# Cross-attention: when the three parts of the keys are made, and in which order they are sent

## The chip, the cores and the metric

One NeuronCore of a Trainium2 chip runs the whole program in one launch. The metric is the device time of one execution in microseconds (us), the median of several runs. The core's engines run side by side and meet at semaphores: TensorE (PE in the profile; its weight loads PEld), VectorE (DVE), ScalarE (ACT), GpSimd (POOL) and SyncE (SP), which here only issues DMA transfers. TensorE's clock has two levels, 1.2 and 2.4 GHz; the profile shows the granted clock as 0.50 and 1.00.

## The reference, cut to what matters

x is 8 batches of 256 rows of 256, and six sub-layers follow one another, each as x = x + f(layernorm(x)). The second one is a cross-attention with 16 heads of 16 columns, in which the causal mask puts 0, not minus infinity, on the scores:

```python
qh, kh, vh = (proj(q, wq), proj(k, wk), proj(v, wv))     # (b, 16, 256, 16)
scores = jnp.einsum('bhqd,bhkd->bhqk', qh, kh) * scale
scores = jnp.where(tril, scores, 0.0)
attn = jax.nn.softmax(scores, axis=-1)
out = jnp.einsum('bhqk,bhkd->bhqd', attn, vh)
# q is layernorm(x); k and v are the context
```

The others are two linear attentions, a low-rank feed-forward, a gated attention and a mixture of experts.

## The kernel before

Each sub-layer is a stage: a function that returns one program per engine, and the engines run the stages' programs one behind the other. The cross-attention (`cross_attention`) is a pipeline written out by hand. Its time is cut into slots; slot n (0 to 15) of step b is head n of batch b, and every engine has its own list of what it does in which slot (`tensor`, `scalar`, `vector`, `gpsimd`). Within an engine the order of the list is the order of execution, and an engine that waits holds up all that is behind it in its list.

q and k are float32, but the score products run in bfloat16. So each is split into three bfloat16 parts that add up to it, and a head's product becomes one matmul over 6 x 16 = 96 rows: six pairs of a part of q and a part of k stand under one another. The pairing is `Q_PART = (0, 0, 0, 1, 1, 2)` and `K_PART = (0, 1, 2, 0, 1, 0)`. For batch b+3 the keys are made in step b like this: PE projects k in slot 6 (L972, `project_k`); ACT writes part 1 in slot 6 (`part_1`, L1133); DVE subtracts it from k and leaves the rest in float32 in slot 7 (`rest`, L1227); ACT writes part 2 in slot 12 (`part_2`, L1137); POOL subtracts that and writes part 3 in slot 12 (`part_3`, L1328). Queries go the same way from x: PE turns the normalised x (L353) in slot 9, ACT copies it in slot 10 (`copy_x`, L1142), PE projects q in slot 12 (L985), ACT and DVE make parts 1 and 2 in slots 12 to 14, POOL part 3 in slot 15.

The parts lie by columns of the projection over 128 partitions; the score matmuls want a batch's six pairs under one another. So SP sends twelve transfers a batch (`stack`, L949), each 128 KB from SBUF to SBUF, six for k (`stack_k`) and six for q (`stack_q`), in the order of batches, keys first. `stack_k` waits for the last part of k (L952) before its first transfer. The stacked arrays have four places (`RING`), and the parts two. All twelve count on one semaphore per place, and PE waits for all of them before a batch's first score product (`scores`, L1044 and L1045), which comes 22 slots ahead of the batch's own step: batch b+3's in slot 10 of step b+1. The first two batches' keys and queries are made at the end of the stage before (the `lead_` functions), with the same helpers.

From the scores DVE takes each row's maximum (L1264, L1266). In slot 9 it splits a batch's maxima into three parts as well (`split_maxima`, L1278 to L1288, eight operations of 128 x 16, each pair waiting for the pair before). PE turns these in slot 11 (`turn_m`, L995), ACT copies them (L1150), and POOL sends them under the queries (`send_m`, L1336, in slot 10 of its list). Then in the batch's own step PE computes the scores a second time, transposed and less the maximum (`scores_T`, L1056 to L1061), ACT the exponential (L1166), PE the product with v (L1077). POOL divides and adds the result to x in slot 13 (`add_y`, L1343 and L1349). The scores have three PSUM banks, the transposed ones two: a product waits for the maximum of three heads ago, or the exponential of two heads ago.

Of the kernel before, what the change touches and what calls it, by code (L numbers as in the profile page):

```python
# [23 lines left out]
NB, S, D = 8, 256, 256  # L24
# [13 lines left out]
def wait(eng, sem, value):  # L38

    if not (isinstance(value, int) and value <= 0):  # L40
        eng.wait_ge(sem, value)
# [35 lines left out]
def wait_once(eng, b, sem, value):  # L77

    if isinstance(b, int) and b == 0:
        eng.wait_ge(sem, value)  # L80
# [56 lines left out]
class Core:  # L137
# [15 lines left out]
    def sem(self, name):  # L153

        s = (self.stage_sems or self.ctx).enter_context(self.nc.semaphore(name))
        if self.stage_sems is not None:
            self.given.append(s)
        return s
# [16 lines left out]
def batch_of(x, b):  # L175

    return x[:, bass.ds(b * NT, NT)] if not isinstance(b, int) else x[:, b * NT:(b + 1) * NT]


def tile_of(x, b, t):  # L180
    return x[:, bass.ds(b * NT + t, 1)] if not isinstance(b, int) else x[:, b * NT + t:b * NT + t + 1]


class LayerNorm:
# [58 lines left out]
    def normalise(self, dve, x, s_turned):  # L243


        def phase(b, par):
            if self.is_done(b):
                return
            dve.wait_ge(self.s_rstd, b + 1)
            wait(dve, s_turned, b - 1)  # L250
            for t in range(NT):
                ins = dve.tensor_scalar(self.xn[:, par, t, :], tile_of(x, b, t), self.mv[:, par, t, 0:1],  # L252
                                        self.rstd[:, par, t:t + 1], ALU.subtract, ALU.mult)
            ins.then_inc(self.s_xn, 1)
        return phase
# [600 lines left out]
def cross_attention(c, x, w):  # L856
# [14 lines left out]
    LED_K, LED_Q, LED_V = 2, 2, 1  # L871
# [23 lines left out]
    qp, kp = c.take([P, 2, 3, NC * S], BF16), c.take([P, 2, 3, NC * S], BF16)  # L895
    qr, kr = c.take([P, NC * S]), c.take([P, NC * S])
# [13 lines left out]
    s_qr, s_kr = sem("qr"), sem("kr")  # L910
    s_q2, s_k2 = sem("q2"), sem("k2")
    s_qp, s_kp = sem("qp"), sem("kp")
# [22 lines left out]
    def slots():  # L935
        for at in range(FIRST, LAST):
            yield at, at // H, at % H

    def stacked(b):
        return 16 * N_DMA * (b // RING + 1)  # L940

    def present(b):
        return 0 <= b < NB

    def stack(sp, b, dst, src, part_of, s_part):
        for r, part in enumerate(part_of):
            sp.wait_ge(s_part[part], b + 1)
            wait(sp, s_st, (b - RING + 1) * H)
            sp.dma_start(dst[r * HD:(r + 1) * HD, b % RING], src[:, b % 2, part, :]).then_inc(s_stack[b % RING], 16)  # L949

    def stack_k(sp, b):
        sp.wait_ge(s_kp, b + 1)  # L952
        stack(sp, b, k6, kp, K_PART, (s_k1, s_k2, s_kp))

    def stack_q(sp, b):
        stack(sp, b, q6, qp, Q_PART, (s_q1, s_q2, s_qp))
# [173 lines left out]
    def part_1(act, b, bank, parts, s_in, s_out):  # L1130
        act.wait_ge(s_in, b + 1)
        wait(act, s_stack[(b - 2) % RING], stacked(b - 2))
        act.activation(parts[:, b % 2, 0, :], bank[:, :], ACT.Copy).then_inc(s_out, 1)  # L1133

    def part_2(act, b, res, parts, s_in, s_out):
        act.wait_ge(s_in, b + 1)
        act.activation(parts[:, b % 2, 1, :], res[:, :], ACT.Copy).then_inc(s_out, 1)  # L1137

    def copy_x(act, b, bank):
        act.wait_ge(s_xT, b + 1)  # L1140
        wait(act, s_q, b)
        act.activation(xnT[:, :, :].rearrange("p a b -> p (a b)"), bank[:, :], ACT.Copy).then_inc(s_xnT, 1)  # L1142

    def scalar(act):
        normalise = ln.scalar(act, x, s_xT)

        def copy_m(b):
            act.wait_ge(s_mT, b + 1)
            wait(act, s_mland, 48 * b)
            act.activation(m_rows[0:3 * H, :], bank_a[0:3 * H, 0:P].bitcast(BF16), ACT.Copy).then_inc(s_mrow, 1)  # L1150
            wait(act, s_sum[1], b - 1)
            act.activation(em[:, b % 2], mx[:, b % 2], ACT.Exp, scale=-SCALE).then_inc(s_em, 1)

        def copy_v(b):
            act.wait_ge(s_v, b + 1)
            wait_once(act, b, s_init, 1 + RING)
            wait(act, s_pv, 4 * (b - 1))
            wait(act, s_suf, b - 1)
            act.activation(v32[:, b % 2, :, :, 0:HD], bank_a[:, :].rearrange("p (t h d) -> p t h d", t=NT, h=H),
                           ACT.Copy).then_inc(s_v32, 1)  # L1160

        def exps(b, n):
            i = b * H + n
            act.wait_ge(s_st, i + 1)
            wait(act, s_pv, i // 4 - 1)
            act.activation(pt[:, n % PT_RING, :], b_st[i % 2][:, 0:3 * P], ACT.Exp, scale=SCALE).then_inc(s_exp, 1)  # L1166

        def copy_o(b, half):
            act.wait_ge(s_pv, b * 4 + 2 * half + 2)
            wait(act, s_on[1], b)  # L1170
            bank = (bank_c, bank_b)[half]
            act.activation(oT[:, half:half + 3:2, :], bank[:, :].rearrange("p (a s) -> p a s", a=2),
                           ACT.Copy).then_inc(s_ot[half], 1)

        part_1(act, 1, bank_a, qp, s_q, s_q1)
        part_2(act, 1, qr, qp, s_qr, s_q2)
        copy_v(0)
        for at, b, n in slots():
            if present(b):
                exps(b, n)  # L1180
            if n == 3 and present(b - 1):
                copy_o(b - 1, 1)
            if n == 3 and LED_V <= b + 1 < NB:
                copy_v(b + 1)
            if n == 6 and LED_K <= b + 3 < NB:
                part_1(act, b + 3, bank_a, kp, s_k, s_k1)
            if n == 7 and LED_K <= b + 3 < NB:
                normalise(b + 3, (b + 3) % 2)
            if n == 10 and LED_K <= b + 3 < NB:
                copy_x(act, b + 3, bank_a)  # L1190
            if n == 11 and present(b + 1):
                copy_m(b + 1)
            if n == 12 and LED_K <= b + 3 < NB:
                part_2(act, b + 3, kr, kp, s_kr, s_k2)
            if n == 12 and LED_Q <= b + 3 < NB:
                part_1(act, b + 3, bank_a, qp, s_q, s_q1)
            if n == 14 and LED_Q <= b + 3 < NB:
                part_2(act, b + 3, qr, qp, s_qr, s_q2)
            if n == 15 and present(b):
                copy_o(b, 0)  # L1200
# [124 lines left out]
    def part_3(pool, b, res, parts, s_in, s_out):  # L1325
        pool.wait_ge(s_in, b + 1)
        wait(pool, s_stack[(b - 2) % RING], stacked(b - 2))
        pool.tensor_tensor(parts[:, b % 2, 2, :], res[:, :], parts[:, b % 2, 1, :], ALU.subtract).then_inc(s_out, 1)  # L1328

    def gpsimd(pool):  # L1330
        norm = ln.gpsimd(pool)

        def send_m(b):
            pool.wait_ge(s_mrow, b + 1)
            for k in range(3):
                pool.dma_start(q6[ROWS + k:ROWS + k + 1, b % RING], m_rows[k * H:(k + 1) * H, :]).then_inc(s_mland, 16)  # L1336

        def add_y(b):
            pool.wait_ge(s_rden, b + 1)
            wait(pool, s_add, b)  # L1340
            for t in range(NT):
                pool.wait_ge(s_sum[t], b + 1)
                ins = pool.tensor_tensor(y[:, t, :].rearrange("p (h d) -> p h d", d=HD),  # L1343
                                         later[:, b % 2, t, :].rearrange("p (h d) -> p h d", d=HD),
                                         rden[:, t, :].unsqueeze(2).broadcast_to([P, H, HD]), ALU.mult)
            ins.then_inc(s_y, 1)
            pool.wait_ge(s_y, b + 1)
            xb = batch_of(x, b)
            pool.tensor_tensor(xb, xb, y[:, :, :], ALU.add).then_inc(s_add, 1)  # L1349

        part_3(pool, 1, qr, qp, s_q2, s_qp)
        for at, b, n in slots():
            if n == 5 and b == NB:
                norm_ahead(c, pool, x)()
            if n == 6 and LED_K <= b + 3 < NB:
                norm(b + 3, (b + 3) % 2)
            if n == 10 and present(b + 1):
                send_m(b + 1)
            if n == 12 and LED_K <= b + 3 < NB:
                part_3(pool, b + 3, kr, kp, s_k2, s_kp)  # L1360
            if n == 13 and present(b - 1):
                add_y(b - 1)
            if n == 15 and LED_Q <= b + 3 < NB:
                part_3(pool, b + 3, qr, qp, s_q2, s_qp)
# [1284 lines left out]
```

## Time and profile before

| | us |
|---|---|
| median of 3 runs (807.75 to 814.95) | 808.17 |
| the profiled execution's own time | 803.78 |
| its span, first to last instruction | 801.9 |
| PE busy in the span | 644.1 (80%) |
| DVE, ACT, POOL busy in the span | 482.2, 349.9, 284.8 |
| mean granted clock of TensorE | 0.91 |

The cross-attention's score products begin at 138.3 us and its last exponential ends at 310.9. Times below are from the start of the span. In a timeline a row reads: start, length, engine, line, operation, what it writes and reads, shape, count of merged instructions, and in brackets the idle time before it and what ended that. "work" is the one region of SBUF that holds all of a stage's tiles, so names don't tell tiles apart; lines do.

### The profile page before, as it was taken

The numbers are of one execution on the slowest core, as the hardware profiler recorded it, in microseconds if no ns is written. First come the engines' busy times: TensorE is split into PE (matmuls) and PEld (weight loads), VectorE is DVE, ScalarE is ACT, GpSimd is POOL, SyncE is SP. The second block draws the span as 40 slices with busy tenths as digits, with TensorE's granted clock in tenths as the row PEclk, the third lists the DMA queues.
The fourth block names the chain that finished last, engine by engine and source line by source line (L and its number), as shares of the span: only waits on it lengthen the run. The fifth ranks groups of instructions, "written<-read, shape, count | busy, mean of one in ns | idle before, by whom it ended". The sixth has DMA issues, their size and how long they took to land.

```text
span 801.9 us, 16243 instructions
## 1 busy us (share of the span) xinstructions
PE 644.1 (80%) x4845; PEld 503.9 (63%) x4846; DVE 482.2 (60%) x1632; ACT 349.9 (44%) x874; POOL 284.8 (36%) x371
## 2 busy tenths in 40 slices
PE   4869896799999897997978776638279999999950
PEld 2547674476777574665755544418268999999950
DVE  3777884766677653544774467774754555555527
ACT  1334344265566465653226676635004434334320
POOL 4471213222333233321114023354013555555535
PEclk9998999699999999999999999975558999999985
DMA  9500009666676600600000000008901221221227
GB/s 274 116 0 2 0 1 107 73 77 65 82 80 81 81 5 4 260 0 11 24 20 2 1 2 1 1 1 275 376 28 53 68 62 60 64 62 59 62 61 262
DMA packets 52637, 57.43 MB, mean 72 GB/s; under 512 B 10105, under 2 KB 46398, under 8 KB 52448
## 3 DMA queue, kind: packets, MB, share of 16 engines
q1 hardware_dynamic: 45312, 44.28, 26.3%
q0 software_dynamic: 5088, 10.30, 4.4%
q10 hardware_dynamic: 2176, 2.10, 0.7%
q8 instruction: 30, 0.49, 0.3%
q14 instruction: 31, 0.25, 0.1%
HBM read 34.44 MB, written 10.09 MB: 56 GB/s over the span
## 4 chain that ended last, share of the span: by engine, by line
PE 45%; DVE 11%; issue 8%; DMA 7%; POOL 5%; SPq 4%; ACT 2%; POOLq 1%; DVEq 0%; ACTq 0%
PE bank L2310 10%; PE bank L2320 10%; DMA work<-work 6%; SPq L949 4%; POOL work L2107 3%; PE bank L1077 2%; PE bank L1846 2%; DVE work L2024 2%; PE bank L1453 2%; PE bank L2288 2%; PE bank L2265 2%; PE bank L1463 1%; PE bank L353 1%; PE bank L2300 1%; PE bank L1444 1%
## 5 line engine op out<-in xcount | busy, mean ns | idle before, releaser
L2367 ACT ACTIVATE work<-bank,early 128x128 f32<-128x128 f32 x180 | 51.5, 369 | 94.8 <-PE bank L2310 94.8
L2310 PE MATMUL bank<-early 128*128 128x128 f32 x720 | 89.2, 278 | 0.0
L2320 PE MATMUL bank<-work 128*128 x360 | 85.1, 380 | 0.7 <-ACT work L2367 0.7
L2310 PEld LDWEIGHTS bank<-early 128*128 128x128 f32 x720 | 85.5, 195 | 0.1
L1166 ACT ACTIVATE work<-bank 128x384 f32<-128x384 f32 x128 | 59.5, 490 | 41.5 <-PE bank L1061 40.9
L2531 POOL DMA_INDIRECT results<-work x45 | 50.5, 1123 | 63.5 <-DVE work L2495 63.5
L2320 PEld LDWEIGHTS bank<-work 128*128 128x128 f32 x360 | 65.0, 190 | 8.0 <-issue 0.9
L2522 POOL DMA_INDIRECT early<-normalised,work x45 | 44.4, 987 | 59.9 <-DVE work L2476 40.0
L1264 DVE CUSTOM_DVE_ANT_0 work<-bank,causal 128x128 f32<-128x128 f32 x128 | 36.5, 285 | 46.9 <-PE bank L1045 42.3
L1944 ACT ACTIVATE work<-bank,work 128x256 f32<-128x256 f32 (+1 forms) x128 | 43.4, 422 | 25.8 <-PE bank L1838 25.8
L1266 DVE CUSTOM_DVE_ANT_0 work<-bank,causal 128x256 f32<-128x256 f32 x128 | 53.7, 420 | 0.2 <-issue 0.2
L353 PE MATMUL bank<-ident,work 128*128 128x128 f32 x224 | 36.9, 291 | 18.5 <-DVE work L252 7.3
L271 POOL TENSOR_TENSOR work<-work,minus_half 128x2 f32<-128x2 f32 x26 | 18.4, 708 | 90.8 <-DVE work L240 90.8
L2482 DVE COPY early<-work 128x1024 f32 x45 | 31.4, 699 | 30.5 <-PE bank L2310 19.0
L1846 PE MATMUL bank<-work,early 32*128 32x256 f32 (+1 forms) x256 | 29.5, 347 | 23.3 <-DVE work L2024 22.4
L2107 POOL TENSOR_TENSOR work<-work,minus_half 128x16 f32<-128x16 f32 x8 | 23.3, 2918 | 67.1 <-DVE work L2051 67.1
L2490 DVE TENSOR_TENSOR early<-bank,early 128x256 f32<-128x256 f32 x45 | 19.1, 424 | 45.8 <-PE bank L2320 45.8
L353 PEld LDWEIGHTS bank<-ident,work 128*128 128x128 f32 x224 | 26.5, 148 | 26.8 <-issue 19.7
L1846 PEld LDWEIGHTS bank<-work,early 32*128 32x128 f32 x256 | 21.8, 184 | 32.9 <-DVE work L2024 30.8
L2024 DVE SCALAR_TENSOR_TENSOR work<-bank,work 128x384 f32<-128x384 f32 x64 | 32.6, 551 | 15.5 <-PE bank L1846 15.2
L233 DVE BATCH_NORM_STATS2 work<-x 128x6 f32<-128x256 f32 (+1 forms) x96 | 35.6, 413 | 9.6 <-DMA x<-in_x 6.1
L1336 POOL DMA_DIRECT2D work<-work x24 | 12.7, 533 | 78.7 <-ACT work L1150 78.7
(325 smaller groups left out, 1620.8 us busy)
## 6 DMA issues: line engine op xcount, KB each, us to landing
work<-work SPq DMA_DIRECT2D x96, 128.0 KB, 6.3
work<-in_L_ffn_w SPq DMA_DIRECT2D x2, 3584.0 KB, 30.7
work<-in_L_ffn_w SPq DMA_DIRECT2D x1, 5120.0 KB, 17.3
work<-results SPq DMA_DIRECT2D x16, 256.0 KB, 5.7
early<-in_ctx_T SPq DMA_DIRECT2D x2, 1024.0 KB, 11.1
work<-in_L_ffn_w SPq DMA_DIRECT2D x1, 2048.0 KB, 10.9
normalised<-early ACTq DMA_DIRECT2D x8, 256.0 KB, 7.0
out<-x SPq DMA_DIRECT2D x8, 256.0 KB, 2.2
```

The lines of the kernel that those rows point to most:

```text
L353: ins = pe.transpose(bank[:, c * S + t * P:c * S + (t + 1) * P], src[:, t, c * P:(c + 1) * P], ident[:, :])
L1166: act.activation(pt[:, n % PT_RING, :], b_st[i % 2][:, 0:3 * P], ACT.Exp, scale=SCALE).then_inc(s_exp, 1)
L1266: dve.tensor_tensor_reduce(out=junk[:, i % 2, P:3 * P], in0=bank[:, P:3 * P], in1=c.causal[:, P:3 * P], scale=1.0, scalar=NEG, op0=ALU.mul ...
L1846: ins = pe.matmul(b_qk[j][:, t * S:t * S + S - t * P], k, q, start=True, stop=True)
L1944: ins = act.activation(slot[:, cols], bank[:, cols], ACT.Exp, bias=bias)
L2024: dve.scalar_tensor_tensor(out=ct[:, h % CT_RING, :], in0=b_qk[j][:, 0:3 * P], scalar=SCALE, in1=dt[:, h % DT_RING, :], op0=ALU.mult, op1= ...
L2107: pool.tensor_tensor(rr, var, c.minus_half[:, 0:NT * H], ALU.pow).then_inc(s_rr, 1)
L2310: ins = pe.matmul(b_h[par][:, f * P:(f + 1) * P], b_.w1s[:, par, n, f * P:(f + 1) * P], b_.xsT[:, par, n, :], start=(n == 0), stop=(n == N ...
L2320: ins = pe.matmul(b_o[par][:, 0:D], b_.hT[:, par, f, :], w2[:, bass.ds(e, 1), f, :].rearrange("p a d -> p (a d)"), start=(f == 0), stop=(f ...
L2367: ins = act.activation(b_.hT[:, par, f, :], banks[2 + par][:, f * P:(f + 1) * P], ACT.Gelu, bias=b_.b1T[:, bass.ds(e, 1), f])
L2522: pool.indirect_dma_start(b_.rows[:, j % ROWS_RING, :], None, xd, bass.IndirectOffsetOnAxis(ap=b_.token[:, j:j + 1], axis=0)).then_inc(s_r ...
L2531: pool.indirect_dma_start(ys, bass.IndirectOffsetOnAxis(ap=b_.dest[:, j:j + 1], axis=0), b_.res[:, j % 2], None, bounds_check=2 * N_TOK - ...
```

## The change

`stack` sends in the order of the parts instead of the order of the rows (for k: the three transfers of part 1, the two of part 2, the one of part 3; for q the order is as before), and `stack_k` no longer waits for part 3 ahead of all: each transfer waits for its own part. In the loop, ACT makes part 2 of k in slot 8 instead of 12, ahead of the copy of the turned x, and POOL makes part 3 in slot 9 instead of 12, ahead of sending the maxima. Nothing else is changed.

```diff
--- before.py
+++ after.py
@@ -943,13 +943,13 @@
         return 0 <= b < NB
 
     def stack(sp, b, dst, src, part_of, s_part):
-        for r, part in enumerate(part_of):
+        for r in sorted(range(len(part_of)), key=lambda r: part_of[r]):
+            part = part_of[r]
             sp.wait_ge(s_part[part], b + 1)
             wait(sp, s_st, (b - RING + 1) * H)
             sp.dma_start(dst[r * HD:(r + 1) * HD, b % RING], src[:, b % 2, part, :]).then_inc(s_stack[b % RING], 16)
 
     def stack_k(sp, b):
-        sp.wait_ge(s_kp, b + 1)
         stack(sp, b, k6, kp, K_PART, (s_k1, s_k2, s_kp))
 
     def stack_q(sp, b):
@@ -1186,12 +1186,12 @@
                 part_1(act, b + 3, bank_a, kp, s_k, s_k1)
             if n == 7 and LED_K <= b + 3 < NB:
                 normalise(b + 3, (b + 3) % 2)
+            if n == 8 and LED_K <= b + 3 < NB:
+                part_2(act, b + 3, kr, kp, s_kr, s_k2)
             if n == 10 and LED_K <= b + 3 < NB:
                 copy_x(act, b + 3, bank_a)
             if n == 11 and present(b + 1):
                 copy_m(b + 1)
-            if n == 12 and LED_K <= b + 3 < NB:
-                part_2(act, b + 3, kr, kp, s_kr, s_k2)
             if n == 12 and LED_Q <= b + 3 < NB:
                 part_1(act, b + 3, bank_a, qp, s_q, s_q1)
             if n == 14 and LED_Q <= b + 3 < NB:
@@ -1354,10 +1354,10 @@
                 norm_ahead(c, pool, x)()
             if n == 6 and LED_K <= b + 3 < NB:
                 norm(b + 3, (b + 3) % 2)
+            if n == 9 and LED_K <= b + 3 < NB:
+                part_3(pool, b + 3, kr, kp, s_k2, s_kp)
             if n == 10 and present(b + 1):
                 send_m(b + 1)
-            if n == 12 and LED_K <= b + 3 < NB:
-                part_3(pool, b + 3, kr, kp, s_k2, s_kp)
             if n == 13 and present(b - 1):
                 add_y(b - 1)
             if n == 15 and LED_Q <= b + 3 < NB:
```

## Rows read from the trace of the kernel before

**Rows 1.** The chain that ended last, by line, 171.63 to 277.51.

```profile
by line: DMA work<-work 42.3%; SPq L949 21.7%; PE bank L1077 8.2%; PE bank L985 7.9%; PE bank L1044 3.8%; PE bank L1061 3.6%; PE bank L1056 3.5%; PE bank L1045 3.5%; issue 3.3%; PE bank L1026 2.5%; PE bank L1058 1.8%; POOL work L1336 1.3%; 
```

**Rows 2.** Waits of the run: who waited for whom, us, times, longest us.

```profile
PE bank L1044 <- DMA work<-work: 9.7, 6, 3.8
```

**Rows 3.** Timeline of PE: the first score product of batches 3 to 7.

```profile
192.85 0.29 PE L1044 MATMUL bank<-work 96*128 96x128 bf16 x1 [1.78 <-DMA work<-work]
...
215.11 0.23 PE L1044 MATMUL bank<-work 96*128 96x128 bf16 x1 [1.67 <-DMA work<-work]
...
236.30 0.23 PE L1044 MATMUL bank<-work 96*128 96x128 bf16 x1 [0.70 <-DMA work<-work]
...
256.79 0.23 PE L1044 MATMUL bank<-work 96*128 96x128 bf16 x1 [1.39 <-DMA work<-work]
...
277.51 0.23 PE L1044 MATMUL bank<-work 96*128 96x128 bf16 x1 [3.81 <-DMA work<-work]
```

**Rows 4.** Windows: length, busy PE PEld DVE ACT POOL, clock, DMA share, GB/s.

```profile
192.85:213.45 20.60, 20.60 (x188) 15.41 (x188) 13.63 (x77) 12.63 (x28) 7.42 (x11) 0.92 0.66 78
215.11:235.60 20.49, 20.49 (x188) 15.70 (x188) 13.54 (x77) 12.62 (x28) 7.46 (x11) 0.92 0.69 80
236.30:255.41 19.11, 19.11 (x188) 14.78 (x188) 14.15 (x83) 12.63 (x28) 7.41 (x11) 1.00 0.70 85
...
192.80:196.10 3.30, 3.25 (x26) 1.80 (x26) 1.29 (x8) 1.36 (x3) 0.00 (x0) 0.50 0.00 0
...
278.10:281.40 3.30, 3.30 (x29) 1.73 (x27) 1.21 (x9) 1.48 (x4) 0.02 (x1) 0.50 0.00 0
...
151.90:162.00 10.10, 8.65 (x27) 5.94 (x28) 4.46 (x29) 2.25 (x5) 4.15 (x5) 0.50 0.45 65
```

**Rows 5.** SP's timeline for one batch; L949's times to landing.

```profile
220.97 7.70 SPq L949 DMA_DIRECT2D work<-work  x12
...
DMA to landing us min/median/max: 3.3/6.3/11.8
```

**Rows 6.** Timelines of ACT, DVE and POOL: one batch's parts of k and q.

```profile
210.78 0.60 ACT L1133 ACTIVATE work<-bank 128x512 bf16<-128x512 f32 x1 [1.24 <-PE bank L972]
211.28 0.49 ACT L1166 ACTIVATE work<-bank 128x384 f32<-128x384 f32 x1
...
212.63 0.87 ACT L1166 ACTIVATE work<-bank 128x384 f32<-128x384 f32 x2
...
221.07 0.60 ACT L1133 ACTIVATE work<-bank 128x512 bf16<-128x512 f32 x1 [1.58 <-PE bank L985]
...
223.24 0.62 ACT L1137 ACTIVATE work<-work 128x512 bf16<-128x512 f32 x1
...
211.65 0.69 DVE L1227 TENSOR_TENSOR work<-bank,work 128x512 f32<-128x512 f32 x1
...
219.77 1.17 POOL L1328 TENSOR_TENSOR work<-work 128x512 bf16<-128x512 f32 x1
...
223.94 1.16 POOL L1328 TENSOR_TENSOR work<-work 128x512 bf16<-128x512 f32 x1 [0.50 <-ACT work L1137]
```

**Rows 7.** Timelines of DVE and PE: the split of the maxima, and its turn.

```profile
213.73 0.25 DVE L1278 TENSOR_SCALAR work<-work 128x16 bf16<-128x16 f32 x2
214.02 0.26 DVE L1281 SCALAR_TENSOR_TENSOR work<-work 128x16 f32<-128x16 f32 x2
...
214.60 0.26 DVE L1288 TENSOR_TENSOR work<-work 128x16 bf16<-128x16 f32 x2
...
238.08 0.29 PE L995 MATMUL bank<-ident_bf,work 128*48 128x128 bf16 x2
```

**Rows 8.** Timelines of DVE, POOL; L2036's lengths (ns min/median/max).

```profile
473.95 0.35 DVE L2036 SCALAR_TENSOR_TENSOR work<-work 128x16 f32<-128x16 f32 x1
...
473.18 1.09 POOL L2112 TENSOR_TENSOR work<-work,early 128x512 f32<-128x512 f32 x1 [0.80 <-DVE work L2059]
...
L2036 DVE SCALAR_TENSOR_TENSOR work<-work x8: 174/350/355, 464.0 to 533.2; 128x16 f32<-128x16 f32 x8
```

## The prediction

> **What bounds the kernel now.** I read the chain of work that ended last first, for the stretch in which the changed transfers run, 171.63 to 277.51 us. There the chain is made of transfers (42.3%) and of SP issuing them (21.7%), though TensorE (PE) is the busy engine [rows 1]. The chain alone overstates them: it follows the last step back even where PE would have been ready hardly earlier. What a transfer costs is the time in which PE stood still for it. The waits of the whole run say that: PE's first score product of a batch (L1044) waited for the stacked q and k six times, 9.7 us in all, 3.8 us at most [rows 2]. Five of them are 1.78, 1.67, 0.70, 1.39 and 3.81 us, for the stacks of batches 3 to 7 [rows 3]; that is 9.35 us, and about 0.3 is left for batch 2. Batches 0 and 1 have no such wait; their stacks, too, are sent sooner, and I count nothing for that.
>
> Then I read windows with the granted clock. A batch's loop from its first score to the point where PE starts to wait for the next stack takes 19.11 us at clock 1.00 and 20.60 us at 0.92, with the same 188 matmuls [rows 4]. The difference, 1.49 us, is a stretch at clock 0.50 (1.2 instead of 2.4 GHz). There are three such stretches in this part: right behind the 1.78 us wait, behind the 1.67 us wait (that batch's loop took 20.49 us at 0.92), and right behind the 3.81 us wait [rows 4]. None follows the waits of 0.3, 0.70 and 1.39 us. So the stack costs 9.7 us of waiting and, as far as the longer waits bring the slow clock, 3 x 1.49 = 4.5 us more: at most 14.2 us, 1.8% of the run. No other stage has a line of this change in it.
>
> **The change, part by part.** I work it out on the batch whose first key part ACT copies at 210.78 us [rows 6]; PE is done with everything ahead of its first score at 235.60 (236.30 minus the 0.70 us wait), and waits for the landing.
>
> *The transfers.* Before, SP starts all twelve at 220.97, when the third key part is made (POOL L1328, 219.77 + 1.17), and issues one each 0.64 us (7.70/12). The quickest lands 3.3 us after its issue [rows 5], so the first at about 224.3; the last at 236.25, just before PE goes on: (236.25 - 224.3)/11 = 1.09 us from landing to landing. The transfers themselves are the limit, not SP. After, the three of key part 1 go out at 211.4 (210.78 + 0.60). Part 2 comes on ACT in slot 8, behind that slot's exponential: the two at 212.63 take 0.87 us together and one (211.28) 0.49, so it starts at 213.01 and ends at 213.63. What it reads is there at 212.34 (DVE L1227, 211.65 + 0.69), so ACT doesn't stall on it. POOL follows 0.08 us later (as 223.94 follows 223.24 + 0.62) and makes part 3 from 213.71 to 214.87. The six key transfers so land from 214.7 to 220.2, before any query part exists. Queries are made as before: 221.07 + 0.60, 223.24 + 0.62, 223.94 + 1.16, hence ready to send at 221.7, 223.9 and 225.1. Six landings at 1.09 us from 225.0 end at 230.5. That is 5.8 us sooner than 236.25, more than the largest wait (3.81 us), so all six waits go: **-9.7 us**. SP has nothing else in its queue here; it now waits between parts, and only a stack's own later parts stand behind it.
>
> *Part 2 moved on ACT.* The 0.62 us at slot 8 push slot 9's exponential from 213.01 to 213.63, and it ends at 214.1. PE's transposed scores of slot 11 need its bank; without the stack's wait PE comes there some 0.6 us behind 213.45, at about the same time. At worst 0.2 us a batch (an estimate from these two times), which the wait for the maxima just below, later than this, covers; without that wait it would count. Next in ACT's queue is the copy of the turned x (slot 10), which waits for PE anyhow. I take 0. Slot 12 gets the 0.62 us back on ACT; there it stood behind nothing that PE waits for.
>
> *Part 3 moved on POOL.* Here I see a new wait. In slot 9 DVE splits the maxima (L1278 to L1288): eight short operations from 213.73 to 214.86 [rows 7], exactly when POOL now runs 213.71 to 214.87. Before, part 3 stood in slot 12 beside score maxima. The trace shows what a long tensor_tensor of POOL does to short DVE operations that read and write SBUF: L2036, with the same operation and size as L1281, takes 0.35 us instead of 0.17 when it starts inside POOL's L2112, and ends at 474.30, 0.03 us behind POOL's end at 474.27 [rows 8]. It waits POOL out. So the split ends later. If its first operation is held, that ends at 214.90 and the rest, 1.13 - 0.17, ends at 215.86. If only the second pair (L1281, two SBUF inputs) is held, 1.13 - 0.46 remain and it ends at 215.57. PE's turn of the maxima (L995) comes 1.78 us behind a batch's first score (238.08 against 236.30) [rows 3, 7], so at 213.45 + 1.78 = 215.23 if the wait at 215.11 is gone (213.45 is where PE begins it), and it starts about 0.05 us behind the split (an estimate, a little under POOL's 0.08 us behind ACT). Loss 0.39 to 0.68 us; I take 0.54, both ends being equally near to L2036. Six batches have a moved part 3: **+3.2 us** (bounds: 0 if not held, 4.1). The maxima queued behind the split on DVE come up to 1.0 us later too; PE needs them only in slot 13, behind the projection of q, since there are three banks of scores.
>
> The Trainium skill ("SBUF — State Buffer", "SBUF: two separate sides") says that VectorE, with two SBUF inputs or in a 2-port mode, and GpSimd take an exclusive lock on a shared port pair for a whole instruction. The trace agrees in L2036's 0.35 us; by that rule the loss is the one above, and without it the sum would be 3.2 us better.
>
> *Freed slots.* POOL's slot 12 now goes straight from the rows of maxima (L1336) to adding y. PE doesn't wait for that work in this stretch, so 0 either way.
>
> *The rows of maxima.* POOL's three small transfers (L1336) now meet the last key transfers. They are due in slot 0, four slots on; queued behind all keys they'd land about 1 us after 220.2 in the worked batch, about when PE gets there; if they share the way, sooner. I take 0 (bound 0.3 us a batch, 1.8 us, an estimate from these times).
>
> *The clock.* With waits of 0.5 us where 1.39 brought no slow stretch, I expect the three stretches to go: **-4.5 us** (bounds: 0 and -4.5).
>
> Sum: -9.7 + 3.2 - 4.5 = -11.0 us (bounds -14.2 and -(9.7 - 4.1 - 1.8) = -3.8). The profiled execution took 803.78 us, its span 801.9, so its like after would be 792.8. It stands 0.5% under the median of the runs, 808.17; on that scale 808.17 - 11.0 = **797.2 us**.
>
> **Rivals.**
> 1. *POOL doesn't hold the split* (it starts at 213.71, the split at 213.73: a few hundredths decide which goes first, and DVE may slip between). Against it: the split is four linked pairs, so POOL gets in between and holds the rest. 808.17 - 14.2 = 794.0 us. Chance 0.15.
> 2. *The slow clock stays.* The new waits stand where PE does small products, and a stretch before, 151.90 to 162.00, was at 0.50 with no wait for a stack [rows 4]. Only 9.7 - 3.2 = 6.5 us come off: 801.7 us. Chance 0.22.
> 3. *The transfers are not sooner.* SP stands at a late part 2 or 3 and the query transfers still set the end. Against it: 5.8 us of slack. Nothing gained, 806 to 808 us. Chance 0.05.
> 4. *Slower: the late turn of the maxima brings long slow stretches.* One as long as 151.90 to 162.00 (8.65 us of busy PE at half the clock, so 4.3 us lost) behind the turn of each batch. Before the clock is counted, 6.5 us are gained against the waits and 4.5 us as the old stretches are replaced: it is slower from the third long one (12.9 against 11.0), 810.1 us; with six, 25.8 us, 823 us. For it: PE stood at 0.50 for all of that stretch without a wait for a stack. Against it: no slow stretch follows the waits up to 1.39 us. Chance 0.05.
>
> **How the numbers follow.** The forecast has 0.53: 797.2 us, its own range 795.5 to 799.5 from the bounds of the held split and one slow stretch more or less. About 1% (8.1 us: under 800.1 or over 816.3) is what a measurement of this kernel can tell from no change. Faster by more: forecast and rival 1, 0.53 + 0.15 = 0.68. Within: rivals 2 and 3, 0.27. Slower: rival 4, 0.05. The range takes in rivals 1 and 2 with 1.5 us for the noise of a median: 792.5 to 803.5.
>
> **What would show it.** In the profile after: SP's first transfer of a stack 0.1 us behind ACT's first key part, none of the six waits of L1044 for a transfer; POOL's L1328 twice a batch, the first just ahead of L1278; L1278 or L1281 with a mean well above 0.17 us and PE's L995 waiting some 0.5 us for DVE L1288 in six batches; the loop of a batch at 19.6 us and clock 1.00. L1278 to L1288 at their old lengths mean rival 1; rows at 0.50 between 170 and 270 us mean rival 2 or 4; L1044 still waiting for a transfer means rival 3 and a wrong working of the landings.

## The result, and the profile after

The changed kernel took 797.0 us (median of 4 runs, 795.83 to 797.71), the kernel before 809.28 on the same chip: a ratio of 0.985 (95% interval 0.981 to 0.990), faster by 1.5%. The forecast was 797.2.

I use three stretches of the cross-attention throughout, all read from PE's first score products: the **lead**, from batch 0's to batch 2's; the **five loops**, from batch 2's to batch 7's; and the **tail**, from there to the end of the last exponential (L1166). Together they are the stage. First these stretches in windows of the two kernels, the lead, the five loops and the tail in three rows (columns: length, busy PE PEld DVE ACT POOL with counts, clock, DMA share, GB/s). Before:

```profile
138.31:171.96 33.65, 28.30 (x159) 18.86 (x158) 24.29 (x152) 11.48 (x24) 6.43 (x12) 0.75 0.79 86
171.96:277.51 105.55, 96.20 (x929) 73.61 (x929) 73.16 (x432) 62.06 (x137) 33.61 (x49) 0.97 0.66 77
277.51:310.85 33.34, 31.68 (x346) 21.55 (x346) 18.28 (x100) 20.37 (x48) 11.93 (x17) 0.95 0.01 4
```

After:

```profile
141.25:173.48 32.23, 26.49 (x159) 17.95 (x158) 24.52 (x150) 11.37 (x24) 6.37 (x11) 0.79 0.61 75
173.48:271.25 97.77, 94.18 (x931) 71.98 (x929) 76.07 (x422) 61.14 (x137) 33.88 (x49) 1.00 0.63 82
271.25:303.40 32.15, 30.37 (x348) 20.84 (x345) 19.90 (x114) 20.99 (x50) 11.91 (x17) 1.00 0.02 4
```

The reader is to see two differences in the middle rows: length minus busy PE is what PE stood, 9.35 us before (the five waits of [rows 3], to the digit) and 3.59 after; and the clock, 0.97 before and 1.00 after. The loops are 7.78 us shorter, the stage 10.4 us (172.5 to 162.2).

What PE waits for in the whole run, after (us, times, longest):

```profile
PE bank L995 <- DVE work L1288: 4.9, 6, 1.8
PE bank L1056 <- DMA work<-work: 0.5, 2, 0.3
```

The row of [rows 2] is gone. In its place PE waits for the split of the maxima (L1288), and twice for the rows of maxima (L1336) to land. Five of the six waits for the split are 0.60 us each and lie in the five loops; the sixth, 1.84 us, lies in the lead, where it was 1.12 before.

The transfers of the worked batch, as SP's issues of one stack and their times to landing (us, min, median, max):

```profile
L950 SPq DMA_DIRECT2D work<-work x12: 547/550/563, 211.4 to 222.8; - x12
...
DMA to landing us min/median/max: 3.3/4.3/5.2
```

The first goes out at 211.4, as forecast, the last at 222.8 instead of about 228 [rows 5]; none landed later than 222.8 + 5.2 = 228.0, and PE takes them at 233.53. That the worked batch stands at the same time in both traces is chance: the first scores start 2.9 us later after the change (141.25 against 138.31), and about as much has been gained up to here. The price stands in the same step, in the timelines of POOL, DVE and PE after:

```profile
213.70 1.16 POOL L1328 TENSOR_TENSOR work<-work 128x512 bf16<-128x512 f32 x1 [5.31 <-ACT work L1137]
...
213.71 1.25 DVE L1278 TENSOR_SCALAR work<-work 128x16 bf16<-128x16 f32 x2
215.00 0.26 DVE L1281 SCALAR_TENSOR_TENSOR work<-work 128x16 f32<-128x16 f32 x2
...
213.26 0.22 PE L1044 MATMUL bank<-work 96*128 96x128 bf16 x1
...
213.77 0.27 PE L1045 MATMUL bank<-work 96*128 96x256 bf16 x1
214.05 0.28 PE L1056 MATMUL bank<-work 99*128 99x256 bf16 x1
...
215.89 0.29 PE L995 MATMUL bank<-ident_bf,work 128*48 128x128 bf16 x2 [0.60 <-DVE work L1288]
```

L1278's pair, 0.25 us at the same place before [rows 7], takes 1.25 us: POOL's part 3 starts 0.01 us ahead and holds it to its own end. PE's turn of the maxima comes 215.89 - 213.26 = 2.63 us behind the batch's first score, 1.78 before.

### The profile page after: what moved, and what is told of

It is laid out like the page before. It is cut to its first block, busy times and chain, and to the rows that moved or that the text cites. A ratio compares the mean times of both kernels' runs of the same rounds, so it can differ in the third digit from the quotient of the medians.

```text
span 794.9 us, 16239 instructions
## 1 busy us (share of the span) xinstructions
PE 641.9 (81%) x4845; PEld 502.1 (63%) x4846; DVE 486.9 (61%) x1632; ACT 349.5 (44%) x874; POOL 285.0 (36%) x371
## 4 chain that ended last, share of the span: by engine, by line
PE 49%; DVE 14%; issue 8%; POOL 4%; DMA 3%; ACT 3%; POOLq 1%; DVEq 0%; SPq 0%; ACTq 0%
PE bank L2310 10%; PE bank L2320 10%; POOL work L2107 3%; PE bank L1846 2%; DVE work L2024 2%; PE bank L1453 2%; PE bank L2288 2%; PE bank L353 2%; PE bank L2265 2%; PE bank L1004 2%; PE bank L972 2%; PE bank L1077 2%; PE bank L1463 1%; DMA work<-work 1%; PE bank L1056 1%
## 5 line engine op out<-in xcount | busy, mean ns | idle before, releaser
L1166 ACT ACTIVATE work<-bank 128x384 f32<-128x384 f32 x128 | 59.6, 490 | 26.7 <-PE bank L1061 26.0
L1264 DVE CUSTOM_DVE_ANT_0 work<-bank,causal 128x128 f32<-128x128 f32 x128 | 36.5, 285 | 33.3 <-PE bank L1045 31.7
L353 PE MATMUL bank<-ident,work 128*128 128x128 f32 x224 | 36.6, 289 | 18.4 <-DVE work L252 7.2
L1846 PE MATMUL bank<-work,early 32*128 32x256 f32 (+1 forms) x256 | 29.5, 347 | 23.3 <-DVE work L2024 22.4
L353 PEld LDWEIGHTS bank<-ident,work 128*128 128x128 f32 x224 | 26.2, 146 | 26.5 <-issue 19.4
L1846 PEld LDWEIGHTS bank<-work,early 32*128 32x128 f32 x256 | 21.9, 184 | 32.9 <-DVE work L2024 30.9
L1328 POOL TENSOR_TENSOR work<-work 128x512 bf16<-128x512 f32 x16 | 18.6, 1161 | 51.4 <-ACT work L1137 51.4
```

Source lines behind the costliest of these rows:

```text
L353: ins = pe.transpose(bank[:, c * S + t * P:c * S + (t + 1) * P], src[:, t, c * P:(c + 1) * P], ident[:, :])
L1846: ins = pe.matmul(b_qk[j][:, t * S:t * S + S - t * P], k, q, start=True, stop=True)
```

## The experiments

The diffs of runs 1 and 2 are against the kernel before, that of run 3 against the changed kernel, that of runs 5 and 6 against run 1; "..." stands for lines left out that are the same in both. The ratios are to the kernel before on the same chip.

**1. The sending alone**, both edits of it (the order of the parts, and no wait for part 3 ahead of all), parts 2 and 3 made in their old slots:

```diff
-        for r, part in enumerate(part_of):
+        for r in sorted(range(len(part_of)), key=lambda r: part_of[r]):
+            part = part_of[r]
...
     def stack_k(sp, b):
-        sp.wait_ge(s_kp, b + 1)
```

> The kernel before with the sending alone changed: transfers in the order of parts, each waiting for its own part; parts 2 and 3 of the keys are made in slot 12 as before. My theory (what counts is that the stack lands before TensorE comes to it, and POOL's part 3 in slot 9 costs 0.6 us a batch by holding DVE's split of the maxima): three of the twelve transfers go out some 9 us sooner, the other nine run from the second key part on and land about 4.7 us sooner than before, more than the largest wait of 3.8 us; no wait of L1044 for a transfer is left, the split is not held (L1278 at 0.17 us), and the time is that of the changed kernel less 6 x 0.6 = 3.6 us: 793.4 us. Rival (the earlier making is what brings the gain): nine of twelve transfers are as late as before, L1044 waits still, about a third of the gain, 804 us.

Measured 793.81 us, ratio 0.983 (0.981 to 0.986). The five loops in windows:

```profile
169.62:262.19 92.57, 92.52 (x930) 72.31 (x928) 71.08 (x422) 61.60 (x137) 33.59 (x49) 1.00 0.61 87
```

PE stands for 0.05 us in 92.57, at full clock: the order of sending alone takes the whole wait away, and the loops are 97.77 - 92.57 = 5.20 us shorter than in the changed kernel. So the earlier making of the parts isn't needed. The two edits of the sending were not run apart; with the old order of rows the third transfer waits for part 3, so I count them as one.

**2. The earlier making alone**, sent in the old order, behind part 3:

```diff
+            if n == 8 and LED_K <= b + 3 < NB:
+                part_2(act, b + 3, kr, kp, s_kr, s_k2)
...
-            if n == 12 and LED_K <= b + 3 < NB:
-                part_2(act, b + 3, kr, kp, s_kr, s_k2)
...
+            if n == 9 and LED_K <= b + 3 < NB:
+                part_3(pool, b + 3, kr, kp, s_k2, s_kp)
...
-            if n == 12 and LED_K <= b + 3 < NB:
-                part_3(pool, b + 3, kr, kp, s_k2, s_kp)
```

> The kernel before with the making alone changed: parts 2 and 3 of the keys in slots 8 and 9, but sent in the old order of rows, all six behind part 3. My theory: keys then go out from about 214.9 instead of 211.4 us in the worked batch and have landed by 224, the queries set the end as in the changed kernel; no wait of L1044 for a transfer, the split is held (L1278 first of the pair near 1.17 us, L995 waits 0.6 us in six batches): 797 us, the same as the changed kernel within 1 us. Rival (the order of sending brings the gain): near the kernel before, 806 to 808 us.

Measured 807.14 us, ratio 0.997 (0.993 to 1.000): my expectation failed by 10 us. What PE waits for:

```profile
PE bank L1056 <- DMA work<-work: 8.2, 6, 2.2
```

The first of these waits in the loops, in PE's timeline:

```profile
184.40 0.28 PE L1056 MATMUL bank<-work 99*128 99x256 bf16 x1 [2.18 <-DMA work<-work]
```

L1336's times to landing between 160 and 300 us, in the kernel before and here:

```profile
DMA to landing us min/median/max: 1.7/1.7/2.3
...
DMA to landing us min/median/max: 1.7/4.6/6.5
```

The five loops here, in windows:

```profile
173.15:280.00 106.85, 96.05 (x930) 72.56 (x928) 76.77 (x421) 61.17 (x137) 33.92 (x49) 0.98 0.65 76
```

L1044 waits for no stack any more, but L1056, which reads the rows of maxima under the queries, now waits 8.2 us. In that step SP issues six 128 KB transfers of keys from 174.8 us on, one each 0.64 us, and POOL the three small rows of L1336 from 176.78 to 177.86, in the midst of them; they land after 4.9 to 6.5 us, the last at 184.36, and L1056 starts at 184.40. Before, L1336 landed in 1.7 us (median): there it went out ahead of the keys, in the changed kernel mostly behind them (last key issued 214.92, landed 220.13; L1336 from 216.89) with 2.9 us, and with the order alone in 1.8. That the large transfers hold up the small ones is read from these times; no run moves L1336 alone. So the wait for the stack became one for the rows of maxima, and the held split costs its 0.60 us a batch here too: PE stands for 106.85 - 96.05 = 10.80 us in the five loops, against 9.35 before, with one slow stretch in them (184.58 to 187.99) in place of two.

**3. The changed kernel with part 3 back in slot 12** (part 2 stays in slot 8, the new sending too):

```diff
-            if n == 9 and LED_K <= b + 3 < NB:
-                part_3(pool, b + 3, kr, kp, s_k2, s_kp)
             if n == 10 and present(b + 1):
                 send_m(b + 1)
+            if n == 12 and LED_K <= b + 3 < NB:
+                part_3(pool, b + 3, kr, kp, s_k2, s_kp)
```

> The changed kernel with POOL's part 3 of the keys put back into slot 12, behind the sending of the maxima. My theory: the split is no longer held (L1278 at 0.17 us, L995 without its 0.6 us wait), the stack still lands in time as only one key transfer is later: 797.0 - 3.6 = 793.4 us. Rival (the long L1278 has another cause, or another wait stands just behind the one for the split): 796 to 797 us, with L1278 still near 1.17 us or L995 waiting for something else.

Measured 795.81 us, ratio 0.986 (0.982 to 0.990). L1278 between 140 and 280 us in the changed kernel (ns, min/median/max; first and last start):

```profile
L1278 DVE TENSOR_SCALAR work<-work x14: 159/172/1173, 154.1 to 272.2; 128x16 bf16<-128x16 f32 x14
```

The same here:

```profile
L1278 DVE TENSOR_SCALAR work<-work x14: 167/171/175, 152.8 to 267.4; 128x16 bf16<-128x16 f32 x14
```

And the five loops here, in windows:

```profile
173.04:266.39 93.35, 93.30 (x930) 72.10 (x928) 71.22 (x422) 61.07 (x137) 33.58 (x49) 1.00 0.68 86
```

The hold is gone, PE no longer waits at L995 in the loops, and the five loops are 97.77 - 93.35 = 4.42 us shorter. Against run 1 they are 93.35 - 92.57 = 0.78 us longer: that is part 2 in slot 8, 0.16 us a batch, the one thing in which the two kernels differ.

**4. The changed kernel again**, for a second trace.

> The changed kernel once more, unaltered, to stand beside the three others and to have a second trace. 797 us; L1278 held near 1.17 us in six batches. If the later start of the first scores in its first trace (141.25 against 138.31 us) is a matter of where the slow clock falls in an execution, the start moves in this trace or in those of the other kernels with the same lead; if it comes with the change, it stays at 141.

Measured 801.03 us, ratio 0.990 (0.986 to 0.994). Five loops in windows:

```profile
171.91:269.86 97.95, 94.16 (x930) 71.97 (x928) 76.04 (x421) 61.13 (x137) 33.91 (x49) 1.00 0.63 82
```

The stretch repeats to 0.2 us (stage 162.6 against 162.2), though the medians of the two timings differ by 4 us. The first scores start at 139.60 us here, and between 136.60 and 141.84 in the other traces, so the 141.25 of the first trace doesn't come with the change. The rest of the span, with nothing of the change in it but the sending of the first two batches' keys, took 629.4 us before, 632.7 in the first trace of the changed kernel and 636.0 in this one. So I judge mechanisms by the stretches, not by the medians.

**5 and 6. A wait put in.** Run 1 plus a last query transfer held back (`late=10`; in run 6 `late=8`), for the six batches made in the loop:

```diff
-            wait(sp, s_st, (b - RING + 1) * H)
+            wait(sp, s_st, (b - 2) * H + late if late and part == 2 else (b - RING + 1) * H)
...
-        stack(sp, b, q6, qp, Q_PART, (s_q1, s_q2, s_qp))
+        stack(sp, b, q6, qp, Q_PART, (s_q1, s_q2, s_qp), late=10 if b >= LED_K else 0)
```

> Sending in the order of parts alone (parts made in their old slots), and the last query transfer of the six batches made in the loop held back until the transposed scores of slot 9, two batches ahead of its own, are on their way: an artificial wait of L1044 for a transfer, by my reckoning of 2.9 us in each of six batches. It asks whether a long wait of TensorE brings the slow clock. Theory (waits of more than about 1.7 us bring a stretch at 0.50 that costs some 1.5 us): 793.8 + 6 x 2.9 + 6 x 1.5 = 820 us, and a stretch at 0.50 behind most of the six waits. Rival (the clock falls on its own, whatever TensorE waits for): 793.8 + 17.4 = 811 us and no stretch at 0.50 right behind the waits, or one by chance.

> The same with the last query transfer held back until slot 7's transposed scores: a wait of L1044 of about 1.1 us in each of six batches, a length behind which no slow stretch stood in the traces so far. Theory (short waits cost only themselves): 793.8 + 6 x 1.1 = 800.4 us and no stretch at 0.50 between 160 and 300 us. Rival (any wait lets the clock fall): 793.8 + 6 x (1.1 + 1.5) = 809 us with stretches at 0.50 behind the waits.

Run 5: 819.47 us, ratio 1.014 (1.008 to 1.019). Three of its six waits, in PE's timeline:

```profile
178.00 0.23 PE L1044 MATMUL bank<-work 96*128 96x128 bf16 x1 [2.96 <-DMA work<-work]
...
224.88 0.23 PE L1044 MATMUL bank<-work 96*128 96x128 bf16 x1 [2.94 <-DMA work<-work]
...
292.17 0.29 PE L1044 MATMUL bank<-work 96*128 96x128 bf16 x1 [3.10 <-DMA work<-work]
```

Windows behind the first and the third:

```profile
179.10:182.40 3.30, 3.30 (x25) 2.06 (x26) 1.22 (x10) 1.97 (x7) 0.85 (x2) 0.50 0.13 16
...
224.88:247.24 22.36, 19.10 (x189) 14.78 (x189) 14.75 (x86) 12.68 (x28) 7.41 (x11) 1.00 0.53 75
```

Behind five of the six waits of 2.94 to 3.26 us the clock goes to 0.50, four times for 3.4 us and once for 6.8 (at the sixth, from 291.68, within the wait); behind the third, as long as the first, it stays at 1.00. Run 6: 802.93 us, ratio 0.991 (0.987 to 0.994). Its last and longest wait, in PE's timeline:

```profile
273.81 0.23 PE L1044 MATMUL bank<-work 96*128 96x128 bf16 x1 [1.50 <-DMA work<-work]
```

Its five loops in windows, and what follows, to 310 us:

```profile
174.28:273.81 99.53, 93.30 (x928) 72.06 (x929) 72.05 (x424) 62.00 (x137) 33.57 (x49) 1.00 0.56 80
273.81:310.00 36.19, 32.90 (x374) 22.62 (x374) 20.08 (x110) 21.41 (x49) 12.22 (x18) 1.00 0.01 3
```

Six waits of 1.16 to 1.50 us, and full clock throughout. Against run 1 the stages are longer by 27.3 us (185.0 against 157.8) in run 5 and 8.3 us (166.1) in run 6. Run 6's is its waits (7.4) and six lost overlaps of 0.16 us (told of below); run 5's is 18.2 us of waits, about 1 of overlaps and, the rest, some 8 of clock. Both rivals fall for these loops: not any wait brings the slow clock, and with no wait (run 1) or short ones (run 6) none comes there. The theory holds as a tendency, not as a law.

**7. The kernel before again**, for a second trace.

> The kernel before, unaltered, for a second trace of it. Theory: six waits of L1044 for transfers again, 9 to 10 us in all, and slow stretches behind the waits over 1.6 us, so the stage from the first score to batch 7's first score takes 139 us again, while the slow stretches outside it may fall elsewhere. Rival (the slow stretches in the stage were chance): waits as before, but the stretches between 160 and 300 us at other places or gone, and the stage 3 to 4.5 us shorter.

One execution took 804.9 us. Two of its waits in PE's timeline:

```profile
193.94 0.29 PE L1044 MATMUL bank<-work 96*128 96x128 bf16 x1 [1.79 <-DMA work<-work]
...
278.57 0.23 PE L1044 MATMUL bank<-work 96*128 96x128 bf16 x1 [3.87 <-DMA work<-work]
```

Windows of the five loops and of the time behind those two waits:

```profile
173.05:278.57 105.52, 96.20 (x928) 73.60 (x929) 73.14 (x432) 62.01 (x137) 33.62 (x49) 0.97 0.65 77
193.94:197.20 3.26, 3.25 (x26) 1.80 (x26) 1.29 (x8) 1.36 (x3) 0.00 (x0) 0.50 0.00 0
...
279.30:282.55 3.25, 3.25 (x29) 1.68 (x28) 1.20 (x11) 1.40 (x4) 0.16 (x1) 0.50 0.00 0
```

The same waits, the same three slow stretches behind the same three of them, the same 105.5 us. That speaks against chance.

**8. The order of sending alone, again.**

> Sending in the order of parts alone, once more, to narrow its time and to see its clock in a second trace. Theory (the order of sending is the whole gain, and making parts 2 and 3 sooner costs 0.6 us a batch): 793.8 us again, 0.983 of before, below the changed kernel's 797 to 801; stage from first score to batch 7's first score 126 us, no wait of L1044 for a transfer, L1278 at 0.17 us. Rival (the first profile was a lucky one): 797 to 801 us like the changed kernel.

Measured 791.65 us, ratio 0.979 (0.976 to 0.981), five loops again 92.57 us, stage 157.8. This is the best version here: parts made in the old slots, each sent when it is made.

## Why the prediction was right, and where its terms were off

The measured terms, for the five loops (the predicted sum is 9.35 us of waits, two slow stretches of 1.49 and five holds of 0.54: -9.35 - 2.98 + 2.70 = -9.63):

| | predicted | measured | from |
|---|---|---|---|
| five waits for the stack | -9.35 | -9.35 | standing PE before, none in run 1 |
| overlap that each wait broke | 0 | -0.78 | busy PE 93.30 (run 6) - 92.52 (run 1) |
| two slow stretches | -2.98 | -2.90 | busy PE 96.20 (before) - 93.30 (run 6) |
| later turn of the maxima | +2.70 | +4.25 | 5 x (2.63 - 1.78) |
| rows of maxima, and what isn't placed | 0 | +1.0 | rest to 97.77 - 92.57 = 5.20 |
| sum | -9.63 | -7.78 | |

**The waits** went, by the working given: key landings from 214.65 to 220.13 (214.7 to 220.2 forecast), the last query at 227.83 (230.5 forecast; it came sooner since PE reached the queries sooner). Rival 3 is out. What I didn't see is that a wait costs more than its idle time: PE starts a product before the one ahead has ended. Run 8, which has no wait there, shows it in PE's timeline:

```profile
231.16 0.63 PE L353 MATMUL bank<-ident,work 128*128 128x128 f32 x4
231.63 0.22 PE L1044 MATMUL bank<-work 96*128 96x128 bf16 x1
```

L1044 starts 231.79 - 231.63 = 0.16 us before the end of L353; where PE has to wait, it starts behind that end, and the 0.16 are lost beside the idle time. (The ends of PE's products are modelled in the profile; that the waits cost 0.16 us each beside the idle time shown is measured, run 6 against run 1.)

**The clock** did what was forecast; rivals 2 and 4 are out. That it was the waits and not chance, runs 5 to 7 speak for: a slow stretch followed 8 of their 9 waits of 1.7 us and more, and none of the shorter ones.

**Part 3 on POOL**: the mechanism was right and rival 1 wrong, the size too small. The first operation of the split is held, the upper of the two cases (0.68), where I took the middle, 0.54. And PE was due at the turn 0.19 us sooner than I reckoned, as its first score came at 213.26 and not 213.45, most of it the overlap again. 0.68 + 0.19 is the 0.85 measured, within 0.02. The Trainium skill ("SBUF — State Buffer", "SBUF: two separate sides") has a GpSimd operation, and a VectorE operation in a 2-port mode or with two SBUF inputs, share a port pair which the one that starts first keeps for its whole instruction. The trace agrees: POOL starts 0.01 us ahead, and L1278 takes 1.17 us instead of 0.17. L1278 has one SBUF input, and whether it ran in a 2-port mode no run here shows.

**Part 2 on ACT**: at 0 with the held split as its cover. The delay that I put at 0.2 us at worst is there (L1056 at 214.05, 0.28 us behind L1045, where 0.11 is usual). In the changed kernel L1288's wait comes later and swallows it; with the cover gone, in run 3, it costs 0.16 us a batch. This part of the sum held.

**The rows of maxima**: taken at 0 with a bound of 0.3 us a batch. PE waited 0.30 and 0.17 us for them, each with its lost overlap, 0.8 us of the 1.0; the rest I haven't placed. The bound of 1.8 us held, but the step was the weakest: in the worked batch the last row landed at 222.59, 2.4 us behind the last key and not 1, and PE was there at 222.34; run 2 shows that the same three small transfers cost 8.2 us when they meet a block of six large ones.

**The sum** was off by 1.85 us in the five loops. The third slow stretch gives 1.2 us in the tail (33.3 to 32.15), as reckoned with it (1.49). The lead is 1.4 us shorter (33.65 to 32.23); the sum had it 0.2 us longer (a wait of 0.33 us less, a hold of 0.54 more). Its mean clock is 0.79 against 0.75 before. The lead of run 2, and that of run 3, in windows:

```profile
140.21:173.15 32.94, 26.72 (x160) 17.95 (x158) 24.55 (x150) 11.38 (x24) 6.40 (x12) 0.79 0.72 81
...
139.82:173.04 33.22, 28.10 (x159) 18.99 (x158) 23.90 (x150) 11.36 (x24) 6.41 (x12) 0.74 0.68 83
```

In the three traces with part 3 in slot 9 (the changed kernel twice, run 2) the last slow stretch of the lead lasts 6.8 us, in the seven others 10.2 us. So the shorter lead goes with that move, in which run 3 differs from the changed kernel; why it does stays open. With the lead the stage comes to -10.4 us (-10.0 in run 4's trace) against a forecast of -11.0, so the nearness of the stage is in part luck: without it the loops and the tail gave -9.0. That the median hit 797.2 to 0.2 us is luck on top: the two timings of the changed kernel gave -12.3 and -8.0 us, and the second, 801.03, lies outside the forecast's own 795.5 to 799.5. (The upper end of the wide range was reckoned wrong: 801.7 + 1.5 is 803.2, not 803.5.)

What the prediction didn't ask is which half of the change does the work. The sending alone shortens the stage by 172.54 - 157.77 = 14.8 us; the earlier making, added to it, takes 4.4 to 4.8 back, and alone it gives 0.6 (172.0).

## What to carry to other kernels

Before making data sooner, look whether the queue already holds back what is made: here each transfer waited for the last part of its group, and letting each go when its own part was ready was the whole gain, and no engine gave anything for it. A step that is moved into another slot has to be held against what runs there on the engine it shares a way with, by start times to a few hundredths of a microsecond, and against the small transfers that are issued near the large ones it sets free. And a wait can be worth more than its idle time: here the lost overlap, and, behind most of the longer ones in these loops, a slow clock.

## What the hardware showed that I had not expected

- Waits and clock: in five traces (before twice, runs 2, 5 and 6) a stretch at 0.50 followed 12 of PE's 14 waits of 1.67 us and more for a transfer in these loops, and none of those of 1.5 us and less. The two exceptions (2.94 us in run 5, 2.11 us in run 2) show that length alone doesn't decide. Other stages show it more strongly. Before, between 474 and 526 us, PE waits six times for 1.68 to 1.78 us at L1846 and the clock stays at 1.00:

```profile
474.08 0.49 PE L1846 MATMUL bank<-work,early 32*128 32x256 f32 x2 [1.78 <-DVE work L2024]
...
474.00:526.00 52.00, 36.79 (x486) 23.70 (x490) 38.81 (x92) 35.14 (x97) 20.24 (x11) 1.00 0.01 2
```

One and the same wait of 2.31 us (L1604) has a slow stretch behind it in the trace of before and none in run 1's. What else decides stays open.

- A DVE operation with a single SBUF input (L1278, 128x16, float32 to bfloat16) was held by POOL's tensor_tensor as a two-input one had been [rows 8]: 1.17 us instead of 0.17. The prediction had left open which of the two cases it would be.
- Three small transfers from POOL's queue, issued in the midst of 128 KB transfers from SP's, took 4.6 us to land (median) instead of 1.7 (run 2).
